# Maxima over partitions by transposition on TensorE, and eight low halves a graph on GpSimd, in a graph network of four blocks

## The diff under test

The two GpSimd reductions over partitions are taken out. For the largest degree TensorE transposes the column of per-partition maxima into one row, and VectorE reduces the row; for the counts TensorE transposes 128 x 8 to 8 x 128, VectorE reduces to 8 x 1, and TensorE transposes that to 1 x 8. The low halves of queries and keys (part_low, four a graph), of the pooling features (blow, two) and of the input of the first convolution (dlow_first, two) are made by GpSimd instead of VectorE. For graph 0 the loads of the mask from tile 2 on stand behind the last stack, and gate_hn of layer 0 stands behind the last weigh of attention. Some planned costs and all constants of the due times are new, so every engine's order is new. In the diff the functions that use nc.gpsimd stand in GpSimd's block, those with pe. in TensorE's, the others in VectorE's, as their instructions say.

```diff
...
 MOST_KEY = (SLOTS - FIXED) * 2 * TILES + 2 * TILES - 1
-PERIOD, BEGIN, STEP, RECUR, LAYER = 233.6, 217.47, -1.56, 120.93, 41.94
-CHOOSE, SLOT, CONVOLVE, SLACK = 167.03, 2.96, 100.99, 0.01
-EDGE, EDGE1, RANK, TURN_EDGE = 117.08, -1024.64, -9.06, 344.7
-LATE, RAW, TABLE = 3, 4, -685.4
-OFFSETS = {"affine_d": 112.1, "average": 50.7, "b_T": -5.2, "barred": -32.8, "elu": -108.9, "exp": 111.3,
...
+PERIOD, BEGIN, STEP, RECUR, LAYER = 295.72, 389.6, -2.71, 50.11, 92.08
+CHOOSE, SLOT, CONVOLVE, SLACK = 252.78, 1.83, -1012.11, 0.01
+EDGE, EDGE1, RANK, TURN_EDGE = 230.33, -863.97, -54.01, 896.5
+LATE, RAW, TABLE = 3, 4, 184.51
+OFFSETS = {"alow": -141.2, "b_T": -1.2, "barred": 36.6, "gate_in": -433.3, "gather": 53.9, "h_load": -102.7,
...
                 add("act", 0.53, ("part_high", g, i, j), ("part_whole", g, i, j), due=due)
-                add("dve", 0.6, ("part_low", g, i, j), ("part_high", g, i, j), due=due)
+                add("pool", 1.22, ("part_low", g, i, j), ("part_high", g, i, j), due=due)
...
                 if t >= 2:
-                    add("sp", 2.4, ("raw", g, t), ("barred", g, t - 2), lag=2.0, due=due)
+                    add("sp", 2.4, ("raw", g, t), ("barred", g, t - 2), *([] if g else [("stack", g, HEADS - 1)]), lag=2.0, due=due)
...
                 for k in range(2):
-                    add("pe", 1.07, ("weigh", g, t, k), *both("prob_T", g, s), ("y_add", g, t - 1), due=due)
+                    add("pe", 1.13, ("weigh", g, t, k), *both("prob_T", g, s), ("y_add", g, t - 1), due=due)
...
             add("dve", 0.09, ("recip", g, t), ("exp", g, HEADS * t + HEADS - 1), ("turn_recip", g, t - 2), due=due)
-            add("pe", 0.36, ("turn_recip", g, t), ("recip", g, t), ("weigh", g, t, 1), due=due)
+            add("pe", 0.45, ("turn_recip", g, t), ("recip", g, t), ("weigh", g, t, 1), due=due)
...
         add("dve", 0.1, ("maxdeg", g), *each("edge", g), due=due + EDGE)
-        add("pool", 8, ("max_all", g), ("maxdeg", g), due=due + EDGE)
+        add("pe", 0.15, ("turn_maxdeg", g), ("maxdeg", g), due=due + EDGE, turns=[(f"{g}.maxdeg", "b", ("max_all", g))])
+        add("dve", 0.2, ("max_all", g), ("turn_maxdeg", g), due=due + EDGE)
...
                 add("dve", 0.6, ("u_low", *at), ("u_high", *at), due=due)
-                add("pe", 0.65, ("gate_hn", *at), ("state_low", *at), due=due,
+                add("pe", 0.65, ("gate_hn", *at), ("state_low", *at), *([("weigh", g, TILES - 1, 1)] if l == 0 else []), due=due,
...
             add("act", 0.52, ("bhigh", g, j), ("affine_b", g, j), due=due)
-            add("dve", 0.6, ("blow", g, j), ("bhigh", g, j), due=due)
+            add("pool", 1.18, ("blow", g, j), ("bhigh", g, j), due=due)
...
         add("dve", 0.15, ("count_max", g), ("counts", g), due=due)
-        add("pool", 8, ("count_all", g), ("count_max", g), due=due)
-        add("dve", 0.47, ("table", g), ("count_all", g), due=due + TABLE)
+        add("pe", 0.15, ("turn_counts", g), ("count_max", g), due=due, turns=[(f"{g}.counts_T", "b", ("count_all", g))])
+        add("dve", 0.2, ("count_all", g), ("turn_counts", g), due=due)
+        add("pe", 0.1, ("row_counts", g), ("count_all", g), due=due, turns=[(f"{g}.counts_row", "b", ("table", g))])
+        add("dve", 0.47, ("table", g), ("row_counts", g), due=due + TABLE)
...
             add("act", 0.5, ("dhigh", g, 0, j), ("affine_d", g, j), due=due)
-            add("dve", 0.6, ("dlow", g, 0, j), ("dhigh", g, 0, j), due=due)
+            add("pool", 1.16, ("dlow_first", g, j), ("dhigh", g, 0, j), due=due)
...
             for k in range(2):
-                add("pe", 3.45, ("relate", g, c, k), ("dlow", g, c, k), ("edge1", g, TILES - 1), *both("deg_T", g),
+                add("pe", 3.45, ("relate", g, c, k), ("dlow", g, c, k) if c else ("dlow_first", g, k), ("edge1", g, TILES - 1), *both("deg_T", g),
...
         slots_f = sb("slots_f", [P, TILES], f32)
-        slots_all = sb("slots_all", [P, TILES], f32)
+        slots_col = sb("slots_col", [TILES, 1], f32)
+        slots_row = sb("slots_row", [1, TILES], f32)
...
         maxdeg = sb("maxdeg", [P, 1], f32)
-        maxdeg_all = sb("maxdeg_all", [P, 1], f32)
...
         out_ready, y_added, beta_added = sem("out_ready"), sem("y_added"), sem("beta_added")
-        maxdeg_found, maxdeg_ready, limited = sem("maxdeg_found"), sem("maxdeg_ready"), sem("limited")
+        maxdeg_found, limited = sem("maxdeg_found"), sem("limited")
...
         h_ready, high_ready, low_ready = sem("h_ready"), sem("high_ready"), sem("low_ready")
-        slots_known, table_ready, onehot_ready = sem("slots_known"), sem("table_ready"), sem("onehot_ready")
+        table_ready, onehot_ready = sem("table_ready"), sem("onehot_ready")
...
-                def max_all(g):
-                    pool.wait_ge(maxdeg_found, g + 1)
-                    nc.gpsimd.partition_all_reduce(maxdeg_all[:, :], maxdeg[:, :], P,
-                                                   bass.bass_isa.ReduceOp.max).then_inc(maxdeg_ready, 1)
-                def count_all(g):
-                    wait_drained(pool, f"{g}.counts")
-                    nc.gpsimd.partition_all_reduce(slots_all[:, :], slots_f[:, :], P,
-                                                   bass.bass_isa.ReduceOp.max).then_inc(slots_known, 1)
...
+                def low_part(dst, src, highs, j, done):
+                    nc.gpsimd.tensor_tensor(dst[:, half_tiles(j), :], src[:, half_tiles(j), :], highs[:, half_tiles(j), :],
+                                            op=ALU.subtract).then_inc(done, 1)
+                def part_low_(g, i, j):
+                    pool.wait_ge(part_high, HALVES * (2 * g + i) + j + 1)
+                    nc.gpsimd.tensor_tensor(parts[i][1][:, half(j)], qk32[:, half(j)], parts[i][0][:, half(j)],
+                                            op=ALU.subtract).then_inc(part_low, 1)
+                def blow(g, j):
+                    pool.wait_ge(high_ready, HALVES * g + j + 1)
+                    low_part(low, h, high, j, low_ready)
+                def dlow_first(g, j):
+                    pool.wait_ge(dhigh_ready, count(g, CONVS, 0) * HALVES + j + 1)
+                    low_part(clow, hc, chigh, j, dlow_ready)
...
+                def turn_maxdeg(g):
+                    turn = f"{g}.maxdeg"
+                    pe.wait_ge(maxdeg_found, g + 1)
+                    nc.tensor.transpose(fill(turn)[0:1, 0:P], maxdeg[:, 0:1], ident[:, :]).then_inc(full(turn), 1)
+                def turn_counts(g):
+                    turn = f"{g}.counts_T"
+                    wait_drained(pe, f"{g}.counts")
+                    nc.tensor.transpose(fill(turn)[0:TILES, 0:P], slots_f[:, :], ident[:, :]).then_inc(full(turn), 1)
+                def row_counts(g):
+                    turn = f"{g}.counts_row"
+                    wait_drained(pe, f"{g}.counts_T")
+                    nc.tensor.transpose(fill(turn)[0:1, 0:TILES], slots_col[:, 0:1],
+                                        ident[0:TILES, 0:TILES]).then_inc(full(turn), 1)
...
-                def part_low_(g, i, j):
-                    dve.wait_ge(part_high, HALVES * (2 * g + i) + j + 1)
-                    nc.vector.tensor_tensor(parts[i][1][:, half(j)], qk32[:, half(j)], parts[i][0][:, half(j)],
-                                            op=ALU.subtract).then_inc(part_low, 1)
...
                     nc.vector.tensor_reduce(maxdeg[:, :], outdeg[:, :], axis=AX.X, op=ALU.max).then_inc(maxdeg_found, 1)
+                def max_all(g):
+                    turn = f"{g}.maxdeg"
+                    nc.vector.tensor_reduce(maxdeg_i[:, :], wait_filled(dve, turn)[0:1, 0:P], axis=AX.X,
+                                            op=ALU.max).then_inc(empty(turn), 1)
...
                         wait_filled(dve, f"{g}.u{LAYERS - 1}_{j}")
-                    dve.wait_ge(maxdeg_ready, g + 1)
-                    link(nc.vector.tensor_copy(maxdeg_i[:, :], maxdeg_all[0:1, :]))
+                    wait_drained(dve, f"{g}.maxdeg")
...
-                def blow(g, j):
-                    dve.wait_ge(high_ready, HALVES * g + j + 1)
-                    low_part(low, h, high, j, low_ready)
...
+                def count_all(g):
+                    turn = f"{g}.counts_T"
+                    nc.vector.tensor_reduce(slots_col[:, :], wait_filled(dve, turn)[0:TILES, 0:P], axis=AX.X,
+                                            op=ALU.max).then_inc(empty(turn), 1)
                 def find_table(g):
-                    dve.wait_ge(slots_known, g + 1)
-                    link(nc.vector.tensor_scalar(slots_all[0:1, :], slots_all[0:1, :], -float(FIXED), 0.0, op0=ALU.add,
-                                                 op1=ALU.max))
-                    link(nc.vector.scalar_tensor_tensor(keys[:, :], slots_all[0:1, :], 2.0 * TILES, slotnum[0:1, 0:TILES],
+                    turn = f"{g}.counts_row"
```

(36 more changed lines are left out.)

## The computation

```python
h = relu(layernorm(x)); x = x + attention(h, adj)      # 4 heads, adj == 0 masked, output normalised
h = relu(layernorm(x)); x = x + gated_graph(h, adj)    # 3 layers: m = h @ W; sum over edges; GRU cell
h = relu(layernorm(x)); x = x + max_pool(adj, h)       # top 25 neighbours by index, elementwise max
h = relu(layernorm(x)); x = x + relational(h, adj)     # 2 convolutions: root + mean over adj == 1, elu
```

```python
scores = where(A != 0, -arange(N), -inf)
vals, idx = top_k(scores, 25)
agg = X[idx].max(axis=2)                               # with -inf where fewer neighbours
degree = (A != 0).sum(-1)
agg = where(degree <= 25, maximum(agg, 0), agg)
out = relu(concat([X, agg]) @ W + b)
```

## The kernel as it stood

| quantity | value |
|---|---|
| time, median of 3 | 1900.62 us (1898.87 to 1901.77) |
| profiled execution, its own time | 1894.08 us |
| span of the profile | 1892.3 us |
| TensorE busy (PE) | 1679.6 us, 89% |
| VectorE busy (DVE) | 1542.5 us, 82% |
| ScalarE busy (ACT) | 1168.0 us, 62% |
| GpSimd busy (POOL) | 431.1 us, 23% |
| granted TensorE clock, mean | 0.963 |

### Profiler output for the unedited kernel

One profiled execution on the slowest core, in us unless ns is written; L12 is line 12 of the kernel. 1 busy time (PEld: TensorE's weight loads), 2 busy tenths in 40 slices (PEclk: granted clock), 3 DMA queues, 4 the chain that ended last, 5 costly groups with the idle time before them and its releaser, 6 DMA issues. The chain is left out here.

```text
span 1892.3 us, 37524 instructions
## 1 busy us (share of the span) xinstructions
PE 1679.6 (89%) x13369; PEld 952.6 (50%) x13369; DVE 1542.5 (82%) x3291; ACT 1168.0 (62%) x2193; POOL 431.1 (23%) x432
## 2 busy tenths in 40 slices
PE   3887699899999899899998999899998999898766
PEld 1553266355654466455663556545663556544213
DVE  4755699779988699788988799897997799885883
ACT  2975498267954489457973589556882588544202
POOL 3510001002610134101521035102430035101310
PEclk7998899899999899999998999999999999999998
DMA  8301420034200431105310341106310342002200
GB/s 224 100 13 31 82 68 13 23 62 120 89 29 7 101 123 46 34 17 133 104 40 12 75 134 62 35 2 141 106 35 23 66 114 68 2 2 46 66 23 12
DMA packets 123139, 117.41 MB, mean 62 GB/s; under 512 B 72384, under 2 KB 98240, under 8 KB 122944
## 3 DMA queue, kind: packets, MB, share of 16 engines
q1 hardware_dynamic: 122944, 114.85, 23.1%
HBM read 77.08 MB, written 4.19 MB: 43 GB/s over the span
## 5 line engine op out<-in xcount | busy, mean ns | idle before, releaser
L1450 DVE TENSOR_TENSOR uT<-uT,G 128x512 f32<-128x512 f32 x752 | 503.2, 677 | 34.5 <-PE G L1104 33.0
L1103 PE MATMUL G<-onehot,high 128*128 128x512 f16 x776 | 302.9, 390 | 80.6 <-DVE uT L1450 65.5
L782 ACT ACTIVATE masked<-masked,negmax 128x1024 f32<-128x1024 f32 x256 | 297.7, 1163 | 58.1 <-DVE negmax L1295 57.7
L991 PE MATMUL AB<-ident,masked 128*128 128x128 f32 x2048 | 313.3, 277 | 17.5 <-ACT probT L793 12.4
L793 ACT ACTIVATE probT<-AB 128x512 f32<-128x512 f32 x512 | 300.7, 606 | 36.8 <-PE AB L991 23.8
L991 PEld LDWEIGHTS AB<-ident,masked 128*128 128x128 f32 x2048 | 246.3, 142 | 116.9 <-issue 28.5
L1104 PE MATMUL G<-onehot,low 128*128 128x512 f16 x776 | 302.5, 390 | 0.0
L719 POOL TENSOR_SCALAR edge<-raw 128x1024 uint8<-128x1024 int32 x64 | 236.2, 3691 | 242.8 <-DMA raw<-in_adj_dram 136.3
L1295 DVE CUSTOM_DVE_ANT_0 masked<-AB,edge 128x1024 f32<-128x1024 f32 x192 | 233.4, 1216 | 10.1 <-PE AB L991 7.8
L981 PE MATMUL AB<-stack 128*128 128x512 f16 x512 | 155.4, 385 | 35.6 <-DVE negmax L1295 28.7
L1103 PEld LDWEIGHTS G<-onehot,high 128*128 128x128 f16 (+1 forms) x776 | 76.5, 99 | 200.8 <-issue 136.2
(11 more groups left out here) (175 smaller groups left out, 2595.6 us busy)
## 6 DMA issues: line engine op xcount, KB each, us to landing
raw<-in_adj_dram SPq DMA_DIRECT2D x128, 512.0 KB, 3.7
stack<-probT SPq DMA_DIRECT2D x128, 128.0 KB, 2.6
ah<-in_x_dram SPq DMA_DIRECT2D x8, 512.0 KB, 4.1
ax<-in_x_dram SPq DMA_DIRECT2D x8, 512.0 KB, 4.5
out_dram<-hc SPq DMA_DIRECT2D x8, 512.0 KB, 6.3
edgeT<-edge SPq DMA_TRANSPOSE x64, 3.4
rows<-in_rows_dram SPq DMA_DIRECT2D x1, 320.0 KB, 3.7
probT<-in_wihT_dram SPq DMA_DIRECT2D x1, 192.0 KB, 3.5
```

The costliest lines, as they stand in the source:

```text
L782: nc.scalar.activation(masked[:, s % WINDOWS, :], masked[:, s % WINDOWS, :], ACT.Exp, scale=-1.0, bias=negmax[:, s:s + 1], accum_out=rowsu ...
L991: last = nc.tensor.transpose(PT[:, j, t * P:(t + 1) * P], masked[:, s % WINDOWS, m * P:(m + 1) * P], ident[:, :])
L1103: nc.tensor.matmul(bank, high[:, t, :], hot[:, half(j)], start=True, stop=False)
L1450: nc.vector.tensor_tensor(uT[:, half(j)], uT[:, half(j)], wait_filled(dve, turn), op=ALU.max).then_inc(empty(turn), 1)
```

## Expected

TensorE was taken as the bound, VectorE close behind. 1900.6 - 40 (standstill) - 9 (start) - 8 (low halves) + 8 (transpositions and hops) = 1852 us, range 1822 to 1886 us.

## Measured

New time over old: 0.9672, so faster.

The kernel after takes 1838.12 us (median of 4 runs, 1834.62 to 1839.92) against 1899.8 us before (median of 4, 1898.87 to 1901.77): a ratio of 0.9672, 95% interval 0.9655 to 0.9689, so 61.7 us less. Its span is 1838.1 us against 1892.3 us, its mean granted clock 0.975 against 0.963. The spans differ by 54.2 us and not by 61.7 us, because the profiled execution of the kernel before was one of its quicker ones (1894.08 us).

What follows compares the result with a forecast made beforehand.

Steps and rivals of the forecast that it cites:

- The standstill of GpSimd: GpSimd idle around its maxima over partitions, stalling VectorE and TensorE; removing both saves 5 us a graph, 40 us over eight.
- Both reductions together: Largest degree and counts: moving both maxima to TensorE and VectorE was credited jointly with 5 us a graph, 40 us.
- The start: Graph 0's first mask step, behind mask tiles awaiting loads: stacks first and a new order return about 9 of 13.3 us.
- The low halves: Eight a graph moved from VectorE to GpSimd, about 0.69 us each: counted as 1 us a graph, 8 us less.
- The transpositions: Three small ones a graph plus extra hops between TensorE and VectorE: about 1 us a graph, 8 us more.
- The new order: All engines' new due times: TensorE waiting 7 us more a graph eats the gain, ending near 1910 us; slower 0.06.

## Afterwards

### Why the prediction was right, and where its steps missed

The forecast was 1852 us with a range of 1822 to 1886 us, mainly from GpSimd's standstill around its reductions; the kernel takes 1838.1 us. The main cause of the 61.7 us is GpSimd's reduction over partitions for the largest degree: with that one instruction a graph left out of the kernel before and nothing else moved it took 1848.4 us against 1902.3 us, 53.9 us less. Around that instruction GpSimd stood still, VectorE waited in its fixed order for what GpSimd owed next, and TensorE for VectorE.

**The standstill of GpSimd (forecast 40 us for both reductions): right mechanism, size too small.** With both left out and the order kept, the kernel took 1844.0 us, 58.0 us less. The timeline of GpSimd in the kernel before shows one of them:

```profile
1413.15 0.57 POOL L692 TENSOR_TENSOR rstd_a<-rstd_a,minus_half 128x1 f32<-128x1 f32 x1
1419.58 0.41 POOL L706 PARTITION_ALL_REDUCE maxdeg_all<-maxdeg  x1 [5.86 <-issue]
1427.71 0.25 POOL L689 TENSOR_SCALAR rstd_y<-meanvar_y 128x1 f32<-128x1 f32 x1 [7.72 <-issue]
```

The reduction takes 0.41 us, but GpSimd does nothing for 5.86 us before it and 7.72 us after it, and no other engine is named as the cause. Both gaps belong to the instruction, since they go when it goes: the kernel before has 48.0 us of such waits before its eight reductions and 60.6 us before the eight rstd_y behind them, and with the reduction left out no rstd_y waits in this way. The trace of the kernel before has two configuration instructions to each reduction, 16 to 8; in the window around the one above, both stand 5.6 us ahead of the reduction, and none stands in the gap behind it:

```profile
L706 POOLq MODIFY_POOL_CONFIG  x16: 11/11/11, 125.7 to 1630.1; - x16
L706 POOL PARTITION_ALL_REDUCE maxdeg_all<-maxdeg x8: 375/384/418, 131.9 to 1635.8; - x8
```

```profile
L706 POOLq MODIFY_POOL_CONFIG  x2: 11/11/11, 1413.9 to 1414.0; - x2
```

The Trainium skill (GPSIMD Engine Reference, Instruction dispatch) says that the configuration instruction can load new code by DMA, and that the first call of a freshly loaded kernel pays about 6 us that no instruction of the profile shows. The 5.86 us before the reduction agree with it; the 7.72 us after it are measured here and are longer, and what GpSimd does in them stays open.

GpSimd is only 23% busy, and neither its 14 us of standstill nor its busy share gives the price. What counts is who waits in order behind it. The next thing GpSimd owed was the inverse deviation of an output tile (rstd_y); VectorE, whose order is fixed, stood 5.73 us before the instruction that takes it, with pooling maxima behind it that needed nothing from GpSimd. TensorE had work for some time and then ran out, waiting for these maxima (uT):

```profile
1429.83 0.38 PE L1103 MATMUL G<-onehot,high 128*128 128x512 f16 x1 [2.35 <-DVE uT L1450]
1434.45 0.38 PE L1103 MATMUL G<-onehot,high 128*128 128x512 f16 x1 [2.19 <-DVE uT L1450]
```

In the 28 us from the step that finds the largest degree on, TensorE was busy 22.22 us, and 27.31 us without the reductions, and the granted clock of the stretch was 0.94 and then 1.00. Its waits for uT were 65.5 us in the whole kernel before and 36.2 us without the reductions. Over the whole kernel the period fell by 6.1 us, so seven periods gave 43 us, and the stretch after the last mark (the finding of the last graph's largest degree) gave 9.8 us. The forecast took 5 us a graph for eight graphs. It read VectorE's gap nearly right, was 1 us a period too low, and left out that the stretch after the last mark gives more than a period; that this is because less work overlaps there is argued, not shown.

**Both reductions together: not told apart.** The forecast gave the gain to both. They stop GpSimd about equally long (5.86 and 7.72 us around the one of the degree, 7.72 and 6.79 us around one of the counts), yet the one of the counts was worth about 4 of the 58.0 us, which lies within the scatter between runs. Behind it came mostly the steps that make the relation mask (edge1), on which nothing waited soon, and its user, the table of extra neighbours, stood far behind in VectorE's order. That this is the reason is argued from the orders.

**The start (forecast 9 us less): wrong.** The first mask step did come 10 us earlier (32.02 instead of 42.04 us), since the mask tiles no longer stand ahead of it in VectorE's order. But the start got no shorter: the largest degree of graph 0, found 4 us after the last mask step of its attention in both orders, came at 129.5 us, against 126.8 us before and 127.8 and 130.6 us in two kernels that left only reductions out and are the same up to there. So nothing of the 9 us came, and no loss is shown either. The trace shows the next wait: the second scores waited 5.93 us for a stack by DMA, and that stack, issued from 30.53 us on, stood in SyncE's order behind a load for the relation mask, which SyncE issued at 30.15 us, when GpSimd's mask step of 26.49 to 30.12 us had ended. The step that failed was to count a removed wait as time won without looking at what ends last behind it. No run isolated this.

**The low halves (forecast 1 us a graph, 8 us less): right in this order.** With them given back to VectorE in the new order the kernel took 1846.5 us, 8.4 us more, and its period was 1.3 us longer. It is a property of the order: in the old one the same move, with the reductions left out, made the kernel 10.0 us slower (1854.1 against 1844.0 us). Both differences are between separately timed runs, in which the kernel before itself spread over 14 us, so their sizes are rough.

**The transpositions (forecast 8 us more): not measured by themselves.** The kernel after with its low halves on VectorE took 1846.5 us, the old order with no maxima over partitions at all 1844.0 us. So the transpositions, the new start and the new order cost 2.5 us together, which is within the scatter of either kernel; what each of the three costs or gives is open.

**The new order.** The forecast named a worse order of all engines as the strongest way to a slower kernel, near 1910 us. Most of the gain does not need the new order, as the old order without the reductions is within 6 us of the kernel after; whether the new order gains a few us that the transpositions cost is open. But the new stages scheduled by the old due times gave 1884.5 us, so new due times were needed to bring the gain out.

The sum came out 14 us too high: the standstill was taken 18 us too small (40 against 58.0), and the start and the transpositions together, 9 us less and 8 us more, came to 2.5 us more instead of 1 us less, the new order included. The 9 us of the start did not come, and of the 8 us set against them for transpositions and hops little can be seen; that these two errors nearly cancel is luck, and it kept the total near.

### What to carry to other kernels

An engine at 23% busy can still be what sets the period: look for its gaps that no other engine ended ("issue"), and then for the engine that waits in order behind them. A short GpSimd instruction that stands between long gaps costs its gaps, and how much of them reaches the end differs with the place: here 54 us for one, about 4 us for the other, and 141 us for both put back into the new order. Not every such gap is of this kind: with neither reduction GpSimd kept seven, 65.2 us in all, where its code waits for a convolution. Try the suspected instruction away with the order kept before crediting anything to a new schedule, and after a change of stages treat the due times as new work.

### What the runs showed of the hardware

A VectorE instruction with both inputs in SBUF can take twice its time while GpSimd runs an elementwise subtraction. The blend step of the kernel after, in the timeline and then as groups of the kernel after and of the one with the low halves on VectorE:

```profile
1016.33 2.99 POOL L720 TENSOR_TENSOR probT<-masked,probT 128x512 f16<-128x512 f32 x2 [12.55 <-ACT probT L781]
1016.84 1.46 DVE L1413 SCALAR_TENSOR_TENSOR probT<-masked,probT 128x512 f32<-128x512 f32 x1
```

```profile
L1413 DVE SCALAR_TENSOR_TENSOR probT<-masked,probT 128x512 f32<-128x512 f32 x24 | 21.2, 885 | 2.5
```

```profile
L1409 DVE SCALAR_TENSOR_TENSOR probT<-masked,probT 128x512 f32<-128x512 f32 x24 | 16.6, 692 | 2.5
```

One such step took 1.46 us beside GpSimd's low halves; the mean of its group is 885 ns, and 692 ns where GpSimd makes none. This is part of why VectorE's busy time fell by 27 us where 44 us of work (64 x 0.69) were taken from it: this group alone adds 4.6 us (21.2 against 16.6). The Trainium skill (SBUF — State Buffer, Who interferes with whom) states that VectorE and GpSimd share one pair of ports, and that a VectorE instruction with two SBUF inputs contends with a GpSimd instruction that reads SBUF; the trace agrees for this pair.
